# FFN rows cross by DMA instead of TensorE, with the input-row chain spread over two tiles

## The edit

The high and low fp16 parts are now made from the rows in SBUF, before they are transposed: ScalarE copies the high part, GpSimd subtracts for the low part. SyncE then issues a DMA that transposes both parts through the DMA crossbar: one for the input rows of a tile (128 x 1024), three for its hidden rows (128 x 1024, 1024, 768). TensorE has no transpose left in this stage. The input-row buffers are doubled, the subtraction of the mean moves to ScalarE two tiles ahead, the reciprocal deviation is folded into the block scales, and the magnitudes of the feed-forward stage stay in SBUF. Low parts are no longer VectorE's; the result of tile i-2 is written at the start of VectorE's tile i.

```diff
+    def centred(self, act, j, p, i):
+        act.wait_ge(self.s["l2"], self.count(j, p, 1, 1))
+        if i >= 2:
+            act.wait_ge(self.s["xl_ok"], self.count(*self.prev(*self.prev(j, p)), 1, 1))
+        self.nc.scalar.activation(self.xq[p], self.y[p], ACT.Identity, bias=self.lt[p][:, 4:5], scale=1.0
+                                  ).then_inc(self.s["xn_ok"], 1)
...
-    def transposed(self, pe, j, p, i, where):
...
-        for kt in range(self.D // P):
-            m = self.nc.tensor.transpose(self.bank[where][:, kt * P:(kt + 1) * P], self.xq[:, kt * P:(kt + 1) * P],
-                                         self.ident[:])
...
+    def high(self, act, j, p, i):
+        act.wait_ge(self.s["xo_ok"], self.count(j, p, 1, 1))
...
+        self.nc.scalar.copy(self.xhl[:, 0, :], self.xq[p]).then_inc(self.s["xh_ok"], 1)
+
+    def low(self, pool, j, p, i):
+        pool.wait_ge(self.s["xh_ok"], self.count(j, p, 1, 1))
...
+        self.nc.gpsimd.tensor_tensor(self.xhl[:, 1, :], self.xq[p], self.xhl[:, 0, :], ALU.subtract
+                                     ).then_inc(self.s["xl_ok"], 1)
+
+    def transposed(self, sp, j, p, i):
...
+        sp.dma_start_transpose(self.xt[p], self.xhl[:].rearrange("p a d -> p (a d)")).then_inc(self.xt_dma[p], 16)
...
+            def h_transposed(j, p, i):
+                if i >= 1:
+                    sp.wait_ge(s["dn_ps"], count(*prev(j, p), 1, 1))
+                for c in range(NC):
+                    a = 2 * 512 * c
+                    sp.wait_ge(s["hh_ok"], count(j, p, NC, c + 1))
+                    sp.wait_ge(s["hl_ok"], count(j, p, NC, c + 1))
+                    sp.dma_start_transpose(ht[:, 8 * c:8 * c + 2 * WIDE[c] // P, :], hhl[:, a:a + 2 * WIDE[c]]
+                                           ).then_inc(ht_dma[c], 16)
+
             def body(j, p, i):
...
                 if i >= 2:
                     store(*prev(*prev(j, p)))
+                if i >= 1:
+                    h_transposed(*prev(j, p), i - 1)
+                if i + 3 <= last:
+                    sp.wait_ge(s["xn_ok"], count(*nxt(j, p), 1, 1))
+                    tiles.load(sp, *nxt(j + 1, p))
+                if i < last:
+                    tiles.transposed(sp, *nxt(j, p), i + 1)
...
+            def h_parts(j, p, i):
+                h_back(j, p, 0)
+                h_back(j, p, 1)
+                h_low(j, p, i, 0)
+                h_back(j, p, 2)
+                h_low(j, p, i, 1)
+                h_low(j, p, i, 2)
...
             def body(j, p, i):
+                if i >= 1:
+                    h_parts(*prev(j, p), i - 1)
+                if i + 2 <= last:
+                    tiles.rstd(pool, j + 1, p)
                 if i < last:
-                    tiles.rstd(pool, *nxt(j, p))
                     tiles.scaled(pool, *nxt(j, p))
                     tiles.back(pool, *nxt(j, p))
-                h_back(j, p)
+                    tiles.low(pool, *nxt(j, p), i + 1)
...
             def body(j, p, i):
                 for c in range(NC):
                     gate_up(j, p, i, c)
-                    if i >= 1:
-                        h_transposed(*prev(j, p), i - 1, c)
                 if i >= 1:
-                    down(*prev(j, p), i - 1, 0, 4)
-                if i < last:
-                    tiles.transposed(pe, *nxt(j, p), i + 1, 6)
-                if i >= 1:
-                    down(*prev(j, p), i - 1, 4, FT)
+                    down(*prev(j, p), i - 1)
...
             def body(j, p, i):
                 if i >= 1:
+                    for c in range(NC):
                         h_high(*prev(j, p), i - 1, c)
+                if i + 2 <= last:
+                    tiles.centred(act, j + 1, p, i + 2)
+                silu(j, p, i, 0)
                 if i < last:
+                    tiles.magnitude(act, *nxt(j, p), i + 1)
+                h_abs(j, p, i, 0)
+                silu(j, p, i, 1)
+                if i < last:
+                    tiles.high(act, *nxt(j, p), i + 1)
+                h_abs(j, p, i, 1)
+                silu(j, p, i, 2)
+                h_abs(j, p, i, 2)
...
             def body(j, p, i):
+                if i >= 2:
+                    result(*prev(*prev(j, p)))
+                if i + 2 <= last:
+                    tiles.stats(dve, j + 1, p)
                 if i < last:
-                    tiles.stats(dve, *nxt(j, p))
-                    tiles.normalise(dve, *nxt(j, p), i + 1)
+                    tiles.scales(dve, *nxt(j, p))
                 hidden(j, p, i, 0)
-                if i >= 1:
-                    h_low(*prev(j, p), 0)
                 h_scaled(j, p, i, 0)
                 if i < last:
                     tiles.rounded(dve, *nxt(j, p))
+                h_rounded(j, p, 0)
                 hidden(j, p, i, 1)
-                if i >= 1:
-                    h_low(*prev(j, p), 1)
-                h_rounded(j, p, 0)
                 h_scaled(j, p, i, 1)
+                h_rounded(j, p, 1)
                 hidden(j, p, i, 2)
-                if i >= 1:
-                    h_low(*prev(j, p), 2)
-                h_rounded(j, p, 1)
                 h_scaled(j, p, i, 2)
-                if i < last:
-                    tiles.low(dve, *nxt(j, p), 6)
                 row_scale(j, p, i)
                 h_rounded(j, p, 2)
-                if i >= 1:
-                    result(*prev(j, p))
```

More of the change, by code:

```diff
@@ L854, in body @@
                                 unit_magnitude(rnd, k)
+                        if i == last and n == 5:
+                            tiles.centred(act, 0, 0, 0)
                         if i >= 1 and n % 4 == 3 and n >= 7 and n // 4 - 1 < rnd.size:
@@ L1173, in __init__ @@
         self.yr_in = [sem(f"yr_in{p}") for p in range(2)]
+        self.xt_dma = [sem(f"xt_dma{p}") for p in range(2)]
+        self.ht_dma = [sem(f"ht_dma{c}") for c in range(self.NC)]
         self.y = [xc[:, p, :] for p in range(2)]
[L1175 to L1178, removed]
+        self.xq = [xc[:, 2 + p, :] for p in range(2)]
+        self.bank = bank
+        self.xhl = sb("xhl", [self.P, 2, self.D], f16)
+        self.xt = [qf[:, p, :].bitcast(f16).rearrange("p (k n) -> p k n", n=self.P) for p in range(2)]
         self.st = sb("f_st", [self.P, 6], f32)
-        self.lt = sb("f_lt", [self.P, 8], f32)
+        lt = sb("f_lt", [self.P, 2, 8], f32)
+        self.lt = [lt[:, p, :] for p in range(2)]
         self.xam = sb("xam", [self.P, self.XB], f32)
@@ L1277, in high @@
[L1277 to L1285, removed]
@@ L1299, in ffn @@
     NT = out_rows.shape[0] // P
-    EPS, TINY = 1e-5, 1e-12
+    TINY = 1e-12
     BELOW = 1.0 - 2.0 ** -22
@@ L1358, in per_block, with parts, across @@
         return ap.rearrange("p (b o) -> p b o", o=1).to_broadcast([P, n, BLK])
+    def parts(c):
+        a = 2 * 512 * c
+        return hhl[:, a:a + WIDE[c]], hhl[:, a + WIDE[c]:a + 2 * WIDE[c]]
+    def across(ft, h):
+        c, n = ft // 4, WIDE[ft // 4] // P
+        return ht[:, 8 * c + h * n + ft % 4, :]
     with nc.Block() as block:
@@ L1380, in _ @@
                 sp.dma_start(dn[:, h, :, :], dn_rows[:, h, :, :]).then_inc(s["dn_in"], 16)
-            run_tiles(sp, body)
+            sp.wait_ge(s["xn_ok"], 1)
+            tiles.load(sp, 1, 0)
+            for i in range(NT):
+                body(i // 2, i % 2, i)
+            h_transposed(NT // 2 - 1, 1, last)
             store(NT // 2 - 1, 0)
@@ L1388, in _, with h_back, h_low @@
             g = nc.gpsimd
-            def h_back(j, p):
+            def h_back(j, p, c):
+                a, b = c * 512, c * 512 + WIDE[c]
                 pool.wait_ge(s["hsn_ok"], count(j, p, 1, 1))
[L1392 to L1397, removed]
+                pool.wait_ge(s["hq_ok"], count(j, p, NC, c + 1))
+                g.tensor_tensor(blocks(hb[p][:, a:b]), blocks(hb[p][:, a:b]),
+                                per_block(hsn[:, a // BLK:b // BLK], WIDE[c] // BLK), ALU.mult
+                                ).then_inc(s["ho_ok"], 1)
+            def h_low(j, p, i, c):
+                a, b = c * 512, c * 512 + WIDE[c]
+                high, low = parts(c)
+                pool.wait_ge(s["hh_ok"], count(j, p, NC, c + 1))
+                g.tensor_tensor(low, hb[p][:, a:b], high, ALU.subtract).then_inc(s["hl_ok"], 1)
+            def h_parts(j, p, i):
[5 more added lines that the diff above has]
+                h_low(j, p, i, 2)
             def body(j, p, i):
+                if i >= 1:
+                    h_parts(*prev(j, p), i - 1)
+                if i + 2 <= last:
+                    tiles.rstd(pool, j + 1, p)
                 if i < last:
-                    tiles.rstd(pool, *nxt(j, p))
                     tiles.scaled(pool, *nxt(j, p))
                     tiles.back(pool, *nxt(j, p))
-                h_back(j, p)
+                    tiles.low(pool, *nxt(j, p), i + 1)
+            tiles.rstd(pool, 0, 1)
             run_tiles(pool, body)
+            h_parts(NT // 2 - 1, 1, last)
         @block.tensor
```

(108 more changed lines are left out.)

117 lines of the change are left out of this document (57 added, 60 removed).

## What the kernel has to compute

```python
def fp4_quant_dequant(x):
    xb = x.reshape(shape[:-1] + (shape[-1] // 16, 16))
    scale = jnp.maximum(jnp.max(jnp.abs(xb), axis=-1, keepdims=True) / 6.0, 1e-12)
    xn = xb / scale
    idx = jnp.searchsorted(_MID, jnp.abs(xn))
    return (_GRID[idx] * jnp.sign(xn) * scale).reshape(shape)

x = x + tanh(g_xattn[0]) * xattn(layernorm(x), ctx_512, ...)      # 16 heads, 128 context rows
n = layernorm(x)
gate = fp4_linear(n, w_gate)                                      # 512 -> 1408
y = fp4_linear(n, w_up)                                           # 512 -> 1408
h = silu(gate) * y
x = x + tanh(g_ffn[0]) * fp4_linear(h, w_down)                    # 1408 -> 512
```

## Baseline

| | |
|---|---|
| three runs | 1232.98, 1233.80, 1233.82 us |
| span of the profiled execution | 1229.3 us |
| PE (TensorE) busy | 1124.0 us (91%) |
| DVE (VectorE) busy | 1051.4 us (86%) |
| ACT (ScalarE) busy | 412.3 us (34%) |
| POOL (GpSimd) busy | 415.9 us (34%) |
| chain that ended last, PE's share | 59% |

### One profiled run, no edit

One profiled execution on the slowest core, in us unless ns is written; L12 is line 12 of the kernel. 1 busy time (PEld: TensorE's weight loads), 2 busy tenths in 40 slices (PEclk: granted clock), 3 DMA queues, 4 the chain that ended last, 5 costly groups with the idle time before them and its releaser, 6 DMA issues.

```text
span 1229.3 us, 18349 instructions
## 1 busy us (share of the span) xinstructions
PE 1124.0 (91%) x6145; PEld 559.3 (46%) x6145; DVE 1051.4 (86%) x2192; ACT 412.3 (34%) x706; POOL 415.9 (34%) x401
## 2 busy tenths in 40 slices
PE   5377999999998568999999999999999999999998
PEld 3142443443453224455555555555555555555554
DVE  5787988988987777988988988988988988988976
ACT  1324565555554252223223222222222222222222
POOL 4313645645642652322322222222232232132131
PEclk8787999999999789999999999999999999999999
DMA  5743434434416235010010010010010010010010
GB/s 208 248 152 98 126 125 138 131 113 141 130 64 187 57 107 186 18 43 26 29 48 26 26 51 26 26 51 26 26 51 26 26 51 26 26 44 33 17 35 18
DMA packets 65924, 91.71 MB, mean 75 GB/s; under 512 B 16984, under 2 KB 32096, under 8 KB 65632
## 3 DMA queue, kind: packets, MB, share of 16 engines
q1 hardware_dynamic: 65024, 90.20, 22.9%
q10 hardware_dynamic: 864, 1.05, 0.2%
HBM read 57.68 MB, written 19.66 MB: 63 GB/s over the span
## 4 chain that ended last, share of the span: by engine, by line
PE 59%; DVE 2%; ACT 0%; POOL 0%; issue 0%; POOLq 0%; ACTq 0%; DVEq 0%
PE bank L1426 36%; PE bank L1456 18%; PE bank L1443 3%; PE bank L1273 2%; DVE h L1568 0%; DVE ham L1552 0%; DVE h L1549 0%; DVE h L1578 0%; DVE h L1575 0%; POOL h L1395 0%; DVE hrc L1564 0%; ACT sg L1488 0%; ACT L1488 0%; DVE htl L1599 0%; DVE hrc L1566 0%
## 5 line engine op out<-in xcount | busy, mean ns | idle before, releaser
L1426 PE MATMUL bank<-gate_up,qf 128*128 128x512 f16 (+1 forms) x2304 | 473.4, 362 | 6.4 <-DVE qf L1284 2.4
L1426 PEld LDWEIGHTS bank<-gate_up,qf 128*128 128x128 f16 x2304 | 225.6, 98 | 228.3 <-issue 4.0
L1395 POOL TENSOR_TENSOR h<-h,hsn 128x512 f32<-128x512 f32 (+1 forms) x96 | 107.3, 1141 | 333.1 <-DVE hsn L1594 332.6
L1456 PE MATMUL bank<-down_w,hth 128*128 128x512 f16 x704 | 209.4, 379 | 0.0
L1488 ACT ACTIVATE sg<-bank,cgu 128x512 f32<-128x512 f32 (+1 forms) x96 | 62.6, 652 | 410.0 <-PE bank L1426 410.0
L1456 PE MATMUL bank<-down_w,htl 128*128 128x512 f16 x352 | 133.4, 379 | 0.0
L1456 PEld LDWEIGHTS bank<-down_w,hth 128*128 128x128 f16 x704 | 68.8, 98 | 69.2
L618 PE MATMUL bank<-woh,ohl 128*128 128x512 f16 x256 | 81.9, 385 | 11.5 <-DVE xr L938 8.3
L1549 DVE TENSOR_TENSOR h<-sg,bank 128x512 f32<-128x512 f32 (+1 forms) x96 | 61.5, 640 | 32.0 <-ACT sg L1488 30.6
L1578 DVE SCALAR_TENSOR_TENSOR h<-hm,h 128x512 f32<-128x512 f32 (+1 forms) x96 | 85.8, 893 | 3.3
L928 DVE TENSOR_REDUCE nm<-bank 128x4 f32<-128x512 f32 x128 | 80.6, 678 | 1.9 <-PE bank L581 1.9
(11 more groups left out here) (178 smaller groups left out, 1810.4 us busy)
## 6 DMA issues: line engine op xcount, KB each, us to landing
xc<-in_x_dram SPq DMA_DIRECT2D x8, 1024.0 KB, 5.6
qs<-qh SPq DMA_DIRECT2D x64, 128.0 KB
xr<-in_x_dram SPq DMA_DIRECT2D x8, 1024.0 KB, 5.1
x_after_attention<-xr SPq DMA_DIRECT2D x32, 256.0 KB, 2.5
xc<-x_after_attention SPq DMA_DIRECT2D x32, 256.0 KB, 3.0
yr<-x_after_attention SPq DMA_DIRECT2D x32, 256.0 KB, 2.6
out_dram<-yr SPq DMA_DIRECT2D x32, 256.0 KB, 2.0
qs<-ql SPq DMA_DIRECT2D x32, 128.0 KB
```

The source lines that it names most:

```text
L1395: g.tensor_tensor(blocks(hb[p][:, a:b]), blocks(hb[p][:, a:b]), per_block(hsn[:, a // BLK:b // BLK], WIDE[c] // BLK), ALU.mult).then_inc(s ...
L1426: m = mm(bank[2 * c + half][:, 0:WIDE[c]], a[:, kt, :], w[:, kt, col:col + WIDE[c]], start=n == 0, stop=n == 3 * KT - 1)
L1456: m = mm(bank[7][:], a[:, ft, :], w[:, ft, :], start=ft == 0 and n == 0, stop=ft == FT - 1 and n == 2)
```

## Measured

Run time went up by 0.58%.

The changed kernel takes 1239.84 us (median of four runs, 1239.69 to 1240.94) against 1233.81 us for the kernel before (median of four runs, three of them in the table above). The medians stand at 1.0049; the ratio worked out from the single runs is 1.0058, 95% interval 1.0044 to 1.0072 (the ratios further down are of this kind and lie up to 0.001 off those of the medians). It is 6 us slower, where 49 us less was forecast. The profiled execution's span is 1237.9 us, 8.6 us over that of the kernel before.

What follows compares the result with a forecast made beforehand. TensorE was to bound the feed-forward stage at 21.5 us a tile, VectorE just under; 31 periods x 1.75 = 54 us saved, less the last tile's growth, net about 49: 1233.8 - 49 = 1185 us, range 1173 to 1212.

Steps and rivals of the forecast that it cites:

- 49 us less: Whole kernel: 54 us saved over 31 periods, less the last tile's growth, net about 49 us from 1233.8 us.
- TensorE set the pace before, and its transposes held it 1.75 us a tile: Feed-forward stage: TensorE busy 199.85 of 200 us, 23.28 us a tile; fifteen fp32 transposes, 1.75 us, come off it.
- the 21.5 us forecast: Feed-forward stage: TensorE's time for one token tile once its transposes are gone, 21.5 us.
- Low parts on GpSimd, VectorE near 20.8 us and just under TensorE: Feed-forward tile: VectorE loses 3.2 us of work; 17.5 us plus gaps, waiting and GpSimd traffic gives near 20.8 us.
- waiting for magnitudes: VectorE's tile: a term of about 0.7 us in the sum near 20.8 us.
- GpSimd's heavier traffic: VectorE's tile: a term of 1 us in the sum near 20.8 us, for GpSimd's added subtractions.
- The rival of the prediction, crossings that are late or fill the queue: Each tile's transposing DMAs: over 23.3 us on the queue or late hidden rows; at 26 us, about 1320 us; slower 0.09.
- The slack forecast: Crossings of 0.72 MB hidden and 0.26 MB input rows a tile: some 8 us of slack each, by order of waits.
- the milder miss: Feed-forward stage: VectorE at 22 to 22.5 us a tile, kernel 1200 to 1215 us; no separate chance given.
- The last tile grows by about 5 us: Last tile, without TensorE work to hide behind: about 4 us of subtractions, 3 of a crossing, less some 2 of VectorE.

## Looking back

### Why the prediction was wrong

The main cause: VectorE, which was to drop under TensorE's time, stayed at 23.19 us a tile, because its operations with two operands in SBUF stood still while GpSimd worked, 4.1 us a tile against 1.0 us before. With the three GpSimd subtractions for the hidden rows cut to one column (the others left zero), and VectorE's instructions the same, the kernel took 1187.1 us instead of 1239.8.

- **TensorE set the pace before, and its transposes held it 1.75 us a tile: right.** In the run with one-column low parts TensorE was busy in all of 200 us at a period of 21.31 us, near the 21.5 us forecast, and the kernel took 1187 us where 1185 us was forecast. The readings behind the 1.75 us (0.44, 0.44, 0.33 and about 0.6) add up to 1.81; the period fell by 1.93 us in that run, from 23.24 us.
- **Low parts on GpSimd, VectorE near 20.8 us and just under TensorE: wrong, and this is the step that failed.** The sum was 17.5 us of busy time, 1.6 of gaps, 0.7 of waiting for magnitudes and 1 for GpSimd's heavier traffic. The term that failed is the last, VectorE's loss to GpSimd: the first 17.5 already held the old 1.0 us of standing, so 2.0 us of it stood in the sum; it measured 4.1. The rest was sound: VectorE's own work with its gaps was forecast at 18.1 us and is 23.19 - 4.1 - 0.8 = 18.3, the wait for magnitudes is 0.8. The step was priced by the amount of GpSimd's work, where its place counts: the subtractions lengthen GpSimd's burst from 3.35 us to 6.5 us, over the row statistics, a run of small operations that hang on each other; that is 2.3 of the 3.1 us more. The other 0.7 us comes from one rounding operation that now meets GpSimd's multiplication of the input rows, and it stayed in the run of 1187.1 us. The trace of the kernel before showed it already in small: an addition of two single numbers a partition, 433 ns where the subtraction behind it took 146, and a rounding operation, 885 ns where its twin took 639.
- **That this was cause and not company** is shown by moving the statistics to a place where GpSimd is idle: their four slow operations fell from 0.65 to 1.01 us to 0.15 to 0.16 us each, and the kernel to 1211.1 us with all work kept; not all of the 2.6 us came through, as the input rows' scales then met GpSimd's burst (0.6 us) and VectorE waited 1.04 us for the SiLU. With the hidden rows' subtractions done by VectorE itself it took 1212.4 us, 27 us less than with GpSimd doing them: 1.7 us a tile of work more, 2.3 us of standing less.
- **The rival of the prediction, crossings that are late or fill the queue: did not come.** With every hidden crossing issued twice the period stayed at 23.19 us and the kernel took 1240.8 us. The 256 KB of input rows landed 2.8 us after their issue, where 3 us had been put down for a crossing with no row behind it. The slack forecast, some 8 us each, was too large: in the changed kernel the first hidden crossing lands 4.5 us before TensorE is through with gate and up (907.0 and 911.5 us), the one of the input rows 0.8 us before it is read (919.65 and 920.45 us). TensorE's 1.7 us of idle time a tile was no cause either: without the wait that showed it the kernel took 1240.9 us.
- **VectorE at 22 to 22.5 us, 1200 to 1215 us, was named as the milder miss**; it was the right kind of miss, and still 0.7 us too small. The range (1173 to 1212 us) and the chance of 0.09 for slower leaned on a sum that put VectorE 0.7 us below TensorE, with its term for GpSimd a guess.
- **The last tile grows by about 5 us: the number came out, by luck.** Its down product starts when the crossing lands at 1225.9 us and ends at 1234.6 us, 8.5 us later than before, of which 3.2 us were late already; that leaves 5.3. The forecast had 4 us of subtractions and 3 of a crossing, less 2 of VectorE, between the row scales and down; that way grew by 2.5 us only (4.3 to 6.8). The way from gate and up to the row scales grew by 1.5 us, and down itself by 1.3 us, at a lower clock; the sum held neither.
- **The entry was left out: 9 us.** The forecast had no term for it. The statistics now run two tiles ahead, and in the first tile VectorE waits 7.5 us for input rows that are queued behind 2.9 MB of down weights. With those loads exchanged the kernel took 1232.3 us, level with the kernel before. This is what makes it slower instead of the same; it is not why the 49 us are missing.

The Trainium skill, SBUF — State Buffer, section "SBUF: two separate sides", calls the port pair that VectorE and GpSimd share an exclusive lock and not a split of bandwidth, held for the whole instruction, and names VectorE operations with two SBUF inputs among those that need it, against a GpSimd operation that reads SBUF. The trace agrees: three of the four small operations end within 0.02 us of one of GpSimd's, and two with one tensor of one element a partition and a constant pass through in 0.15 us.

### What to carry to other kernels

Before an elementwise operation is moved from VectorE to GpSimd, look at what VectorE does in that time: operations with two SBUF operands there are longer by what is left of the GpSimd operation (0.3 to 0.86 us each in this case), which weighs most on small ones, and the profile calls it busy, not waiting. The sign is one line with two durations, or a 128x1 operation that takes 0.43 to 1.01 us where 0.15 is usual. Place GpSimd's bursts beside VectorE work that did not stand here: the update of the result, which reads one operand from PSUM, took 0.74 us inside the burst (902.14) and 0.75 with GpSimd idle (1234.68), and the reduction for the statistics, which reads one tensor, 0.68 us inside and 0.69 outside. When a chain is started a tile earlier, follow its first load through the queue at the entry of the stage.

### What the runs showed of the hardware

- A crossing of 256 KB (input rows, 128x1024 fp16) landed 2.8 us after its issue, as soon as the plain 256 KB load of rows, 2.9 us. The Trainium skill, Advanced Engine Details and Errata, section "X-Bar Transpose (TRN2)", has transposing DMAs as fast as regular ones; for the time to landing of this size the trace agrees. In the DMA engines' time it does not: with each hidden crossing issued twice, 6.2 MB more took 14.1% more of the 16 engines' 200 us, 2.3% a MB, where the kernel before, with plain transfers alone, moved 7.1 MB in 11.7%, 1.65% a MB.
- The standing goes both ways: GpSimd's multiplication of the input rows took 1.44 us in place of 1.06 where it started 0.16 us behind a VectorE rounding operation (913.26 and 913.10 us).
- An operation with one tensor and a per-partition scalar from SBUF, 128x32, also stood behind GpSimd, 711 ns against 242, when the statistics were moved.
- TensorE's waits cost twice. After its 11.47 us of idle time at the entry the next 72 matmuls took 17.28 us instead of 14.42, and after 7.45 us behind the last tile the 33 of down took 8.65 instead of 7.29. The stretches of the changed kernel show the granted clock (the figure behind POOL's; 1.00 is the 2.4 GHz level, 0.50 the 1.2 GHz level, and what lies between is a mean over both):

```profile
490.00:503.00 13.00, 1.53 (x9) 0.65 (x8) 10.91 (x23) 5.55 (x9) 3.93 (x4) 0.69 0.13 24
503.00:520.00 17.00, 17.00 (x73) 7.72 (x72) 16.09 (x37) 5.30 (x9) 9.37 (x9) 0.84 0.28 71
1225.00:1235.00 10.00, 8.65 (x33) 3.48 (x33) 0.32 (x1) 0.00 (x0) 0.70 (x1) 0.81 0.30 77
```
